# A four-layer graph network: one-row products of the update stage replaced, its row loads begun first, and 36 row scatters moved to the rank stage

### What is the reference?

```python
h = relu(layernorm(x))
m = relu(concat([h[src], h[dst], edge_attr]) @ eW1 + eb1) @ eW2 + eb2
agg = segment_sum(m, dst)                      # per node
h_upd = relu(concat([h, agg]) @ nW1 + nb1) @ nW2 + nb2
x = x + layernorm(h + h_upd) * ln_gamma + ln_beta
```

### Which lines change?

Four things. (1) In the update stage the products with one row are gone: the bias `eb2` times the degree is added by VectorE while it copies the sums out of PSUM (which ScalarE did before), with the degrees loaded to all partitions; the bias `nb2` is added to `H` ahead of time by VectorE (`residual`). (2) The row loads of that stage's scatters are issued before most of the weights. (3) Nine groups (36 scatters) of the update stage now go in the rank stage: POOL issues them behind its gathers of `x`, through a ring of three buffers, and `find_places` computes the places of the first 48 columns right after the first 12 look-ups. (4) `begins` lies in a part of `H` that is free then.

```diff
-MAKE_GROUPS, ROW_TURNS, UPDATE_GROUPS = 12, 11, 57
-PROJECT_GROUPS = EDGE_C // HERE - MAKE_GROUPS - UPDATE_GROUPS - ROW_TURNS
+RANK_GROUPS, MAKE_GROUPS, ROW_TURNS, UPDATE_GROUPS = 9, 12, 11, 48
+PROJECT_GROUPS = EDGE_C // HERE - RANK_GROUPS - MAKE_GROUPS - UPDATE_GROUPS - ROW_TURNS
+RANK_COLS = -(-RANK_GROUPS * HERE // COLS) * COLS
...
# rank_edges
+        scattered = RowScatter(ph, S, A, 0, RANK_GROUPS, 3)
+        s_placed = ph.sem("first_places_ready")
...
# sync, between the two loops
+                sp.wait_ge(s_placed, 1)
+                scattered.load(sp)
...
# gpsimd
                 for b in range(NB):
                     pool.indirect_dma_start(out=S["X"][:, b, :], out_offset=None, in_=A["x"][:, :],
                                             in_offset=bass.IndirectOffsetOnAxis(ap=S["x_row"][:, b:b + 1], axis=0)).then_inc(s_x, 16)
+                scattered.some(pool, 0, RANK_GROUPS * HERE)
                 pool.wait_ge(s_x, 16 * NB)
+                scattered.finish(pool)
...
# vector; find_places is the ten steps that were done for all columns at the end
                 for t in range(MAKE_AT):
                     look_up(t)
+                find_places(slice(0, RANK_COLS))
+                dve.nop().then_inc(s_placed, 1)
...
                 for t in range(MAKE_AT, TURNS):
                     look_up(t)
+                find_places(slice(RANK_COLS, EDGE_C))
...
# RowScatter
+    def load_first(self, sp):
         sp.wait_ge(self.cleared, 1)
-        for g in range(self.groups):
+        for g in range(self.ring):
+            self.load_group(sp, g, g)
+
+    def load_more(self, sp):
+        for g in range(self.ring, self.groups):
             k = g % self.ring
-            if g >= self.ring:
-                sp.wait_ge(self.stored[k], g // self.ring * (16 * HERE))
+            sp.wait_ge(self.stored[k], g // self.ring * (16 * HERE))
             self.load_group(sp, k, g)
...
# update_nodes, sync
                 load(eW2[:, :, :], chunks(A[L + "eW2"]), s_w)
-                load(eb2, A[L + "eb2"].rearrange("(a f n) -> a f n", a=1, n=P), s_w)
-                load(deg_row, S["deg_d"].rearrange("(a b n) -> a b n", a=1, n=P), s_w)
+                load(eb2[:, :], A[L + "eb2"].rearrange("(f p) -> p f", p=P), s_agg)
+                load(degrees, rows_of(S["deg_d"], NL).rearrange("p (b n) -> p b n", n=P), s_agg)
+                scattered.load_first(sp)
                 load(nW1[:, :, :], chunks(A[L + "nW1"]), s_w_up)
...
                 N.load(sp)
-                scattered.load(sp)
+                scattered.load_more(sp)
...
# update_nodes, scalar
-                def aggregate(b):
-                    act.wait_ge(s_M, b + 1)
-                    act.activation(aggT[:, :, :], psM[:, 0:D].rearrange("p (c n) -> p c n", c=2), ACT.Copy).then_inc(s_mT, 1)
...
# update_nodes, tensor
                         for c in range(4):
-                            pe.matmul(psM[:, f * P:(f + 1) * P], eW2[:, c, f * P:(f + 1) * P], sumsT[:, c, :], start=(c == 0), stop=False)
-                        last = pe.matmul(psM[:, f * P:(f + 1) * P], eb2[:, f, :], deg_row[:, b, :], start=False, stop=True)
+                            last = pe.matmul(psM[:, f * P:(f + 1) * P], eW2[:, c, f * P:(f + 1) * P], sumsT[:, c, :], start=(c == 0), stop=(c == 3))
...
                     for c in range(4):
-                        pe.matmul(psY[:, 0:D], upT[:, c, :], nW2[:, c, :], start=(c == 0), stop=False)
-                    pe.matmul(psY[:, 0:D], S["ones"][0:1, :], rows[0:1, 0, :], start=False, stop=True).then_inc(s_Y, 1)
+                        last = pe.matmul(psY[:, 0:D], upT[:, c, :], nW2[:, c, :], start=(c == 0), stop=(c == 3))
+                    last.then_inc(s_Y, 1)
...
# update_nodes, vector
+                def aggregate(b):
+                    dve.wait_ge(s_M, b + 1)
+                    if b:
+                        dve.wait_ge(s_U, b)
+                    for f in range(2):
+                        last = dve.scalar_tensor_tensor(aggT[:, f, :], degrees[:, b, :], eb2[:, f:f + 1], psM[:, f * P:(f + 1) * P], ALU.mult, ALU.add)
+                    last.then_inc(s_mT, 1)
+
+                def residual(b):
+                    return step.put(dve.tensor_tensor(Y[:, b, :], S["H"][:, b, :], rows[:, 0, :], ALU.add))
+
+                dve.wait_ge(s_agg, 32)
+                aggregate(0)
                 N.prepare(dve, step)
-                dve.wait_ge(s_w_norm, 32)
+                dve.wait_ge(s_w_norm, 48)
+                begun = residual(0)
                 for i in ROUNDS:
+                    if 1 <= i < NB:
+                        aggregate(i)
                     if 1 <= i < NB + 1:
                         b = i - 1
                         dve.wait_ge(s_Y, b + 1)
-                        dve.tensor_tensor(Y[:, b, :], psY[:, 0:D], S["H"][:, b, :], ALU.add).then_inc(s_y, 1)
+                        step.until(begun)
+                        dve.tensor_tensor(Y[:, b, :], psY[:, 0:D], Y[:, b, :], ALU.add).then_inc(s_y, 1)
+                        if i < NB:
+                            begun = residual(i)
```

More of the change, by code:

```diff
@@ L499, in rank_edges @@
         first = ph.sb("first", [P, NB])
-        begins = ph.sb("begins", [P, NB, NB])
+        begins = S["H"].rearrange("p b f -> p (b f)")[:, 5 * TILE:5 * TILE + NB * NB].rearrange("p (a b) -> p a b", b=NB)
         lane_b = ph.sb("lane_b", [P, NB], BF16)
@@ L744, in _ @@
                 begin0(step)
+                scattered.clear(dve)
                 step(dve.tensor_copy(src_h[:, :, :], folded(S["src_i"][:, :])))
@@ L827, in look_up, with find_places @@
                     step(dve.tensor_reduce(place[:, cols(t)], look, AX.X, ALU.add))
+                def find_places(own):
+                    to, near, far = S["place_i"][:, own], place[:, own].bitcast(I32), S["src_i"][:, own]
+                    step(dve.tensor_tensor(to, place[:, own], above[:, own], ALU.add))
+                    step(dve.tensor_scalar(near, to, P - 1, 2, ALU.bitwise_and, ALU.logical_shift_left))
+                    step(dve.tensor_scalar(far, to, 7, QE - 1, ALU.logical_shift_right, ALU.bitwise_and))
+                    step(dve.tensor_tensor(near, near, far, ALU.bitwise_or))
+                    step(dve.tensor_scalar(far, to, 9, 9, ALU.logical_shift_right, ALU.logical_shift_left))
+                    step(dve.tensor_tensor(near, near, far, ALU.bitwise_or))
+                    step(dve.tensor_scalar(far, to, 7, None, ALU.logical_shift_right))
+                    step(dve.tensor_scalar(near, near, no_far[:, 0:1], None, ALU.mult))
+                    step(dve.tensor_scalar(far, far, many[:, 0:1], None, ALU.mult))
+                    step(dve.tensor_tensor(to, near, far, ALU.add))
                 low(0)
@@ L847, in _ @@
                     look_up(t)
-                to, near, far = S["place_i"][:, :], place[:, :].bitcast(I32), S["src_i"][:, :]
+                find_places(slice(RANK_COLS, EDGE_C))
                 last_col = S["place_i"][:, EDGE_C - 1:EDGE_C]
[L850 to L859, removed]
                 step(dve.tensor_tensor(last_col, last_col, dump[:, :], ALU.add))
@@ L904, in load @@
     def load(self, sp):
+        self.load_first(sp)
+        self.load_more(sp)
+    def load_first(self, sp):
         sp.wait_ge(self.cleared, 1)
-        for g in range(self.groups):
+        for g in range(self.ring):
+            self.load_group(sp, g, g)
+    def load_more(self, sp):
+        for g in range(self.ring, self.groups):
             k = g % self.ring
-            if g >= self.ring:
-                sp.wait_ge(self.stored[k], g // self.ring * (16 * HERE))
+            sp.wait_ge(self.stored[k], g // self.ring * (16 * HERE))
             self.load_group(sp, k, g)
@@ L1069, in make_tables @@
         n_loads = 3
-        ROWS_AT, ROWS_N = 0, 0 if gat else MAKE_GROUPS
+        ROWS_AT, ROWS_N = RANK_GROUPS, 0 if gat else MAKE_GROUPS
         ROWS_FIRST = 8
@@ L1225, in edge_mlp @@
         feat = ph.sb("feat", [P, RING_0, QE, EROW])
-        scattered = RowScatter(ph, S, A, MAKE_GROUPS, ROW_TURNS, 1)
+        scattered = RowScatter(ph, S, A, RANK_GROUPS + MAKE_GROUPS, ROW_TURNS, 1)
         dense = ph.sb("dense", [P, 2, QE, ED])
@@ L1591, in update_nodes @@
         ROWS_N = UPDATE_GROUPS * HERE
-        scattered = RowScatter(ph, S, A, MAKE_GROUPS + ROW_TURNS, UPDATE_GROUPS, 2)
+        scattered = RowScatter(ph, S, A, RANK_GROUPS + MAKE_GROUPS + ROW_TURNS, UPDATE_GROUPS, 2)
         Y = S["big2"][:, :, 0:D]
@@ L1600, in update_nodes @@
         nW2 = ph.sb("nW2", [P, 4, D])
-        eb2 = S["big2"][0:1, 0:2, D + P:D2]
+        eb2 = ph.sb("eb2", [P, 2])
         nb1 = ph.sb("nb1", [P, 4])
         rows = ph.sb("rows", [P, 3, D])
-        deg_row = S["big2"][0:1, :, D:D + P]
+        degrees = S["big2"][:, :, D:D + P]
         psR = ph.ps("psR", [P, 4, P])
@@ L1608, in update_nodes @@
         N = NextTables(ph, S, A, 1, Y, rows[:, 1, :], rows[:, 2, :])
+        s_agg = ph.sem("degrees_loaded")
```

(14 more changed lines are left out.)

### What does the profiler show before the change?

How to read it: one execution, slowest core, us unless ns; L and a number is a source line. 1 busy time by engine, 2 the same in 40 slices (tenths; PEclk the granted TensorE clock), 3 DMA queues, 4 the chain that set the end, 5 groups by cost and what they waited for, 6 DMA issues and landing times. The chain is left out here.

```text
span 3888.9 us, 59566 instructions
## 1 busy us (share of the span) xinstructions
PE 2771.6 (71%) x13639; PEld 1620.0 (42%) x13639; DVE 2915.7 (75%) x6788; ACT 940.1 (24%) x2734; POOL 2594.1 (67%) x2675
## 2 busy tenths in 40 slices
PE   5445789999998899699999977799999640000007
PEld 4335533333332688456666644466665420000004
DVE  7897648888897334299999967599999766666664
ACT  0011112222221232245545422122222120000004
POOL 0386567777776477677777747577777447777772
PEclk8555699999999899799999989899999865555559
DMA  4487437777776433377777732688887424444440
GB/s 200 131 261 233 118 115 208 210 209 210 211 226 177 81 68 68 84 211 211 212 212 211 210 85 76 171 239 238 239 237 234 126 74 108 108 109 108 108 103 34
DMA packets 430094, 629.44 MB, mean 162 GB/s; under 512 B 254381, under 2 KB 290834, under 8 KB 428832
## 3 DMA queue, kind: packets, MB, share of 16 engines
q0 software_dynamic: 168064, 505.00, 45.7%
q1 hardware_dynamic: 252608, 94.37, 9.7%
q10 hardware_dynamic: 9312, 28.71, 2.3%
HBM read 549.09 MB, written 78.40 MB: 161 GB/s over the span
## 5 line engine op out<-in xcount | busy, mean ns | idle before, releaser
L1291 POOL DMA_INDIRECT edge_ring<-tab,edge_rec x480 | 476.0, 992 | 160.8 <-issue 136.2
L2353 POOL DMA_INDIRECT state<-tab,edge_rec x480 | 453.9, 946 | 156.9 <-issue 145.9
L1979 PE MATMUL edge_psS<-edge_terms,ident 128*128 128x256 f32 x1952 | 472.3, 386 | 19.1 <-DVE edge_psS L2023 18.7
L2525 PE MATMUL gate_psT<-ident,gate_hb 128*128 128x128 f32 x50 | 9.9, 286 | 612.1 <-ACT gate_hb L2486 612.1
L1979 PEld LDWEIGHTS edge_psS<-edge_terms,ident 128*128 128x128 f32 x1952 | 360.7, 192 | 201.1 <-DVE edge_psS L2023 154.3
L1859 POOL DMA_INDIRECT state<-tab,edge_rec x360 | 340.4, 946 | 122.7 <-issue 106.9
L1859 POOL DMA_INDIRECT state<-tab,edge_feat x360 | 340.4, 946 | 121.5 <-issue 107.1
L1358 PE MATMUL edge_psX<-state,ident 128*128 x720 | 374.4, 630 | 33.7 <-DVE edge_ring L1393 33.3
L1393 DVE TENSOR_TENSOR edge_ring<-edge_psX,edge_ring 128x1024 f32<-128x1024 f32 x240 | 292.7, 1220 | 79.4 <-DMA edge_ring<-tab,edge_rec 37.7
L1998 PE MATMUL edge_psX<-state,ident 128*128 128x512 f32 x720 | 344.6, 602 | 6.9 <-DMA state<-tab,edge_feat 4.5
L2055 DVE TENSOR_TENSOR edge_prod<-edge_psX,state 128x1024 f32<-128x1024 f32 x240 | 293.9, 1225 | 6.8 <-issue 2.3
(11 more groups left out here) (499 smaller groups left out, 6099.6 us busy)
## 6 DMA issues: line engine op xcount, KB each, us to landing
sorted_d<-state SPq DMA_DIRECT2D x8, 2312.0 KB
feat_d<-state SPq DMA_DIRECT2D x32, 528.0 KB, 5.5
edge_feat<-sorted_d SPq DMA_DIRECT2D x116, 136.0 KB
edge_feat<-feat_d SPq DMA_DIRECT2D x113, 132.0 KB
state<-tab,edge_rec POOLq DMA_INDIRECT x840
state<-src_rows ACTq DMA_DIRECT2D x26, 512.0 KB
state<-low_rows ACTq DMA_DIRECT2D x26, 512.0 KB
edge_ring<-tab,edge_rec POOLq DMA_INDIRECT x600
```

What stands on the lines that cost most here:

```text
L1291: pool.indirect_dma_start(out=ring[:, k, s, :], out_offset=None, in_=S["tab0"][:, :], in_offset=bass.IndirectOffsetOnAxis(ap=rec[:, k, R_S ...
L1979: last = pe.matmul(so_far, S["ident"][:, :], terms[:, s, :], start=False, stop=(s == QE - 1), skip_group_check=True)
L2353: pool.indirect_dma_start(out=ring[:, k, s, :], out_offset=None, in_=S["tab3"][:, :], in_offset=bass.IndirectOffsetOnAxis(ap=rec[:, k, R_S ...
```

### How long did it take before?

| what | value |
|---|---|
| timed runs | 3891.11 us median (3884.87 to 3893.51, 3 runs) |
| profiled execution | 3890.64 us, span 3888.9 us |
| busy share, whole span | PE 71%, DVE 75%, POOL 67%, ACT 24% |
| row scatters (L913) | update 228, project 96, make 48, first edge stage 44; median 969 ns in the update stage |
| row scatters, from issue to landing | 2.2 us median |
| busy in 1400 to 1450 us (update stage) | PE 50.00, DVE 19.24, ACT 15.23, POOL 37.97 us |
| busy in 400 to 420 us (rank stage) | PE 19.11, DVE 16.18, POOL 2.39 us |

### Faster or slower?

| kernel | median | range | runs |
|---|---|---|---|
| before | 3893.28 us | 3884.87 to 3896.95 | 5 |
| changed | 3873.86 us | 3868.54 to 3874.58 | 5 |

The account below looks back on a forecast made before the run. The prediction took POOL, with PE some 14 us behind, to bound the update stage, and PE after the change. Update stage -44 us and rank stage +13 us sum to -31 us, or 3860 us, range 3848 to 3874 us.

Parts of the forecast that it names:

- two engines share the end of the update stage, PE 14 us behind POOL: Update stage before the change: POOL ends it, PE lies some 14 us behind, so a gain needs both shortened.
- PE would be the limit afterwards, and the stage 44 us shorter: Update stage: PE's chain ends near 1580 us, POOL alone near 1575 us, so the stage ends 44 us earlier.
- The PE term: Update stage: dropping PE's one-row products saves 1.45 us a round, 36 us over 25 rounds.
- POOL would save 46 us on the 36 scatters and begin some 4 us sooner: Update stage: 36 scatters fewer at 1.27 us save 46 us; loads issued earlier let POOL begin some 4 us sooner.
- loading the degrees to all 128 partitions would delay PE's start by about 6 us, and the added VectorE work fit: Update stage: 1.6 MB of degrees ahead of the up weights costs 6 us at the start; VectorE's idle time takes its work.
- The rival in which the rounds get longer and the scatters stall: Update stage gains 14 us, reloads stall rank scatters another 10 us; about 3900 us; chance of slower 0.03.
- the rank stage would grow by 13 us, POOL's last gather, 36 scatters and one landing: Rank stage: gather ends at 402.7 us, scatters take 46 us, landing 2.2 us; end near 451 us, 13 us later.
- The forecast of no reload stalls: Rank stage: the ring of three buffers hides the reloads between the 36 scatters.
- nothing else would move: All stages other than rank and update: a forecast difference of 0 us.

### Why was the prediction right on the update stage and wrong on the rest?

**Main cause.** The change makes the kernel 0.5% faster (ratio 0.9953, interval 0.9942 to 0.9965) because the update stage, which POOL and PE filled side by side, lost work on both: 36 indirect DMAs of POOL at 1.27 us, and 1.99 us of PE in each of 25 rounds. It is 48 us shorter. The rank stage, where the 36 DMAs went, is 23 us longer, 7.0 us of it a drain of POOL that closes the stage while everything else stands still, and the stages behind the update stage are 11 us longer. So 19 us are left of the 31 that were forecast. Neither half gains alone: with the new update stage and the move undone the kernel was 0.13% slower (ratio 1.0013, interval 1.0002 to 1.0024), its update stage 355.7 us against 355.2; with the move and the old update stage it was 0.22% slower (1.0022, interval 1.0012 to 1.0031), 18.0 us won in the update stage and 22.7 lost in the rank stage.

**That two engines share the end of the update stage, PE 14 us behind POOL: right.** With the move alone the stage fell by 18.0 us, 3.6 of which are a shorter drain of POOL, so 14.4 us until PE held it; POOL then waited 37.8 us for table rows in that stage.

**That PE would be the limit afterwards, and the stage 44 us shorter: wrong in the mechanism, and right in the number by luck.** Before, POOL's last table store ended 346.0 us into the stage; 44 us off that is 302.0, and it ended 301.8 us into it, but because of POOL, whose own chain had been forecast to end 50 us earlier (46 + 4) and ended 44.2 us earlier. The PE term was under-sized: a round of products on one node block fell from 12.53 to 10.54 us, 1.99 us and not 1.45, as the full products right before and behind each one-row product also stand further apart than others. Over 25 rounds that is 50 us against 36, so PE came out ahead of POOL. Two kernels show that POOL ends the stage: with 16 more scatters in the changed update stage it grew by 20.1 us (16 x 1.27 = 20.3), and with the row loads issued behind the weights it grew by 3.8 us though PE waited 4 us less for its weights.

**That POOL would save 46 us on the 36 scatters and begin some 4 us sooner: right in both terms, but incomplete.** It began 3.2 us sooner (13.5 us into the stage against 16.7); further waits for reloads gave 4.2 us back (12.1 against 7.9). Not forecast was a third term, the drain of POOL that closes the stage, 6.1 us before and 2.5 after. The sum is -45.7 - 3.2 + 4.2 - 3.6 = -48.3, measured -47.8.

**That loading the degrees to all 128 partitions would delay PE's start by about 6 us, and the added VectorE work fit: right.** PE's first up product stood 12.0 us into the stage before and 18.8 us after, 6.8 us later. SyncE's next load behind that of the degrees took 7.1 us to issue, which held up the weights and the row loads alike. VectorE went from 78 to 108 us busy in 200 us, and PE kept 200 of 200. The rival in which the rounds get longer and the scatters stall did not happen.

**That the rank stage would grow by 13 us, POOL's last gather, 36 scatters and one landing: this is the step that failed.** It grew by 23.1 us. The sum had no term for what POOL does between its last landing and the barrier, and took its idle time in front of the barrier for room. The next stage was put at 451 us and began at 461.06. Of the 10 us, 7.0 are POOL's drain: from 453.0 to 460.0 us no engine and no DMA did anything, while POOL drained behind its 189th indirect DMA. The barrier behind it is 1.0 us more. The gathers of `x` ended 404.07 us instead of the 402.7 that was reckoned backwards from an idle time of POOL (1.4), the scatters took 47.4 us and not 46 (1.4), and the wait for the last landing ended 1.5 us behind the last scatter and not 2.2 (-0.7), as the 2.2 us count from a scatter's issue. In the kernel before, POOL had drained too, 4.1 us, but in the shadow of SyncE's stores, which ended the stage. The idle time of POOL there, 35 us, was therefore not all room: with five groups moved instead of nine, the 20 scatters cost the rank stage 0.9 us, and the next 16 cost it 22.2 us. The forecast of no reload stalls held; every scatter followed the one before it after the 0.3 us of its issue. In a kernel with the move and the old update stage the rank stage grew by 22.7 us, with the same drain of 7.0 us.

On where such a scatter's cost lies, the Trainium skill, "DMA: Bandwidth & Descriptors", section "Anatomy of one DMA — SWDGE (gpsimd) path", puts the fixed cost of one transfer at about 2.0 us, mostly waiting for write receipt. The trace agrees with the size: a scatter took 2.2 us from issue to landing in the first table stage of the kernel before (median of 48) and 2.5 us in the rank stage of the changed one (median of 36), while POOL itself is busy 0.97 us with it. Data in flight doesn't explain the drain: no DMA moved in its 7 us.

**That nothing else would move: wrong.** The first tables and the first edge stage were 3.5 us shorter, and the stages behind the update stage were each a little longer: +3.2, +1.7, +1.9, +3.5 and +0.5 us, 10.8 in sum. This comes with the new update stage: in the profiles of the five kernels that have it, the stages behind it are 5.9 to 12.2 us longer than in the kernel before, and 0.4 us longer in the one that has the old update stage and the moved scatters. It is also the loss of the kernel with the new update stage alone (8.8 us longer behind the update stage, while its rank and update stages together were no longer than before). The granted clock does not account for it: in the two attention stages behind the update stage it is 0.98 and 0.97 before, 0.99 and 0.97 after. One part is narrowed down. At the end of attention 1 ScalarE stood still for 2.4 us with one 8 KB load of instructions under way; with 25 idle instructions put in place of the 25 that ScalarE had lost, the standstill and the load were gone, and that stage was 627.9 us long instead of 629.5, though the stages behind the update stage were no shorter in sum (12.2 us over the kernel before). The Trainium skill, "Runtime: NRT & Kernel Launch", section "Instruction fetch mechanics", says that a taken branch whose target is not among the instructions fetched ahead makes the engine wait for them. The trace agrees in that a load of instructions lies in the standstill; it has no record of a branch there. The other 8 us stay open: with one profile of each kernel, stages of the same code varied by several us (the project stage from 192.6 to 198.0 us, attention 2 from 638.0 to 641.3), so no single stage tells a cause.

The interval of the ratio excludes the forecast: 31 us would have been 0.9920.

**What stays open.** In the rank stage and in the update stage POOL's drain is the same to 0.001 us in every kernel with the same number of indirect DMAs in the stage (7.016 us with 189 in four kernels), and it grows with that number, 0.08 us each in the rank stage and about 0.10 in the update stage (2.5 us with 217, 4.1 with 233, 6.1 with 253), but its size from one stage to another does not follow that number: 73 in the first table stage give 6.0 us and 121 in the project stage 2.4. What POOL does in it was not found.

### What carries over to other kernels?

Where two engines end a stage within a few per cent of each other, shortening one gives no more than the time by which it outlasts the other: in this update stage 14 us for POOL alone and nothing for PE alone, and 48 us for both. Idle time in front of a barrier is room only up to the engine that ends the stage, less what the idle engine must still do to close it; 20 of the 36 scatters used that room, and the other 16 cost the rank stage (22 us) what they saved the update stage (20 us): with 20 scatters moved the kernel was as fast as with 36 (ratios 0.9948 and 0.9953). Look at the instruction records for a drain before filling an engine's tail, since the summary views call it idle.

### What did the runs show of the hardware?

- POOL's DRAIN behind a stage of indirect DMAs lasted 2.4 to 7.0 us in the rank, first table, update and project stages, with all of that stage's DMAs of POOL landed. In the rank stage: 4.062, 5.704 and 7.016 us behind 153, 173 and 189 DMAs; in the update stage: 2.517, 4.148 and 6.104 us behind 217, 233 and 253. In the edge and attention stages its record is 17 to 23 us long, but it begins there while POOL still works off its last indirect DMAs.
- Taking 25 instructions out of ScalarE's program in one stage cost 2.4 us at the end of the next, where an instruction load of 8 KB then fell into a standstill of ScalarE (2.3 to 2.6 us in four kernels); with 25 idle instructions in their place both were gone.
- A one-row product among full ones cost PE more than the time from its start to the next instruction: for three of them a round that is 1.45 us, and without them the round is 1.99 us shorter, 0.15 of which lie outside the two groups of products they stood in. The full products start 0.11 us apart, but 0.21 us apart right before and right behind a one-row product.
- The load of the degrees to all partitions (1.6 MB) held up SyncE's next load in both orders that were run. SyncE issued it in 0.67 us and then needed 7.06 us for the small row load behind it, and 0.6 to 1 us for each of the next. With the row loads issued last, the load behind the degrees is that of the up weights, and it took 6.66 us. In the kernel before, where the degrees go to one partition (12.5 KB), the same load of the up weights took 0.43 us. In this order: the changed kernel, the one with the row loads last, the kernel before:

```profile
1300.19 0.67 SPq L1640 DMA_DIRECT2D state<-deg_d  x1
1300.90 7.06 SPq L914 DMA_DIRECT2D update_row_out<-in_edge_all  x1
1308.01 0.75 SPq L915 DMA_DIRECT2D update_row_out<-dst_i  x1
```

```profile
1300.35 0.67 SPq L1640 DMA_DIRECT2D state<-deg_d  x1
1301.06 6.66 SPq L1640 DMA_DIRECT2D update_nW<-in_L_gnn_nW  x1
```

```profile
1280.70 0.78 SPq L1618 DMA_DIRECT2D state<-deg_d  x1
1281.52 0.43 SPq L1618 DMA_DIRECT2D update_nW<-in_L_gnn_nW  x1
```
